# GpSimd weighs the full quads and makes the down pieces' high parts; two more quads split; a ring of three for split products; a reordered preamble

### What is the reference?

```python
h = _layernorm(x) * (1 + ca) + sa
x = x + ga * _L0_attn_ref(h, ...)      # preamble: rmsnorm, in_w, two depthwise convolutions, gate, out_w
h = _layernorm(x) * (1 + cb) + sb
# mixture
logits = h @ router_w.T + expert_bias
probs = sigmoid(logits)
top_w, top_idx = top_k(probs, 8)
combine[t, top_idx] = 2.5 * top_w / (sum(top_w) + 1e-9)
h1 = silu(einsum('th,eih->eti', h, w_gate))          # 160 experts, INTER = 64
h1w = h1 * combine.T[:, :, None]
routed = einsum('eti,ehi->th', h1w, w_down)
x = x + gb * (routed + silu(h @ w_gate_shared.T) @ w_down_shared.T)
```

### What was edited?

GpSimd weighs quads 4, 6, 8, 10, 14 and 16 and makes the high parts of down pieces 2 to 9. Quads 12 and 18 become halved; their extra half pieces of weights go where gate pieces 0 and 1 were. The ring of split products has three places; `win_h`, `win_l`, `s_h` and `s_l` of the preamble now live in its third place. In the preamble some operations trade places: the low parts of `win` and `hnT` go ahead of `gmat`, the products for `wz` come behind the values, `zsel` is made behind `rstd2` and by another operation, the bias row of the router is made earlier, and the dummy matmuls (`spin`) are spread otherwise.

```diff
-GRING = 2
+GRING = 3
+HALVED_EVEN = (12,18)
 def full(quad):
-    return quad % 2 == 0
+    return quad % 2 == 0 and quad not in HALVED_EVEN
...
-POOLED = EARLY[7:]
+SPLITS = with_halves(ORDER)
+POOLED = [i for i in SPLITS if i >= GPIECES and i not in EARLY[:7]]
+ACTED = [i for i in SPLITS if i not in POOLED]
+POOL_WEIGHS = [quad for quad in range(SPREAD, QUADS) if full(quad)]
+POOL_AFTER = {i: after - 4 for after, i in [(after, k) for _, after, piece in LATER for k in with_halves([piece])]}
...
+        win_h, win_l = g_h[:, GRING - 1, 0:2 * DI], g_h[:, GRING - 1, 2 * DI:]
+        s_h, s_l = (g_l[:, GRING - 1, i * ML * T:(i + 1) * ML * T].rearrange("p (m t) -> p m t", m=ML) for i in range(2))
...
# SyncE
                 if k >= CRING:
-                    sp.wait_ge(s["gm"], quad - CRING + 1)
+                    sp.wait_ge(*weighed(quad - CRING))
...
# GpSimd
-            g.memset(cwx[:], 0.0).then_inc(s["cx_const"], 1)
-            g.tensor_copy(idf16[:], idf[:]).then_inc(s["cx_const"], 1)
-            g.tensor_copy(zsel[:].rearrange("p (c i a) -> p c i a", c=8, a=2),
...
             pool.wait_ge(s["ve2_set"], 1)
             g.tensor_tensor(rstd2[:], ve2[:], mhalf[:, 0:NT], ALU.pow).then_inc(s["rstd2_set"], 1)
-            for i in POOLED:
+            g.tensor_scalar(zsel[:].rearrange("p (c i a) -> p c i a", c=8, a=2),
+                            v("sel", 0, 16).rearrange("p (c o a) -> p c o a", c=8, o=1).broadcast_to([P, 8, INTER, 2]),
+                            1.0, None, ALU.mult).then_inc(s["cx_const"], 1)
+            g.memset(cwx[:], 0.0).then_inc(s["cx_const"], 1)
+            g.tensor_scalar(idf16[:], idf[:], 1.0, None, ALU.mult).then_inc(s["cx_const"], 1)
+            def split_hi(i):
                 pool.wait_ge(*loaded(i))
+                if i >= PIECES:
+                    pool.wait_ge(s["up_ps"], 4 * (i - PIECES) + 4)
                 g.tensor_scalar(high(i), staged(i), ES, None, ALU.mult).then_inc(s["w_hi_pool"], 1)
+            todo = list(POOLED)
+            split_hi(todo.pop(0))
+            split_hi(todo.pop(0))
+            for quad in POOL_WEIGHS:
+                k = quad - SPREAD
+                pool.wait_ge(s["s_done"], 2 * quad + 2)
+                pool.wait_ge(ld_c[k % CRING], 16 * (k // CRING + 1))
+                g.tensor_tensor(s_slot(quad), s_slot(quad), c_all[:, k % CRING], ALU.mult).then_inc(s["gm_pool"], 1)
+                while todo and POOL_AFTER[todo[0]] <= quad:
+                    split_hi(todo.pop(0))
+            for i in todo:
+                split_hi(i)
...
# VectorE, preamble
-            dve.wait_ge(s["fold1_ps"], 1)
+            dve.wait_ge(s["win_hi"], 1)
+            e.tensor_tensor(win_l[:, DI:], winf[:, DI:], win_h[:, DI:], ALU.subtract).then_inc(s["win_lo"], 1)
+            dve.wait_ge(s["hnT_hi"], 1)
+            e.tensor_tensor(hnT[:, 1, :], TB[:, 0:TH], hnT[:, 0, :], ALU.subtract).then_inc(s["hnT_lo"], 1)
+            dve.wait_ge(s["fold1_ps"], 2)
             dve.wait_ge(s["gz_set"], 1)
             e.tensor_copy(gmat[:]...
...
# VectorE, mixture
             for quad in range(QUADS):
-                weigh(quad)
+                if quad not in POOL_WEIGHS:
+                    weigh(quad)
                 if quad >= 1 and not full(quad - 1):
                     lo(quad - 1)
...
# TensorE, preamble
-            spin(7, CV)
+            spin(4, CV)
...
-            spin(12, CV)
+            spin(6, CV)
...
-            spin(3, CV)
+            for q in range(ML):
+                last = mm(Y[:, P:P + DI + 1], m("hbT", q * P, P), m("pw", q * (DI + 1), DI + 1), start=(q == 0), stop=(q == ML - 1))
+            last.then_inc(s["fold1_ps"], 1)
...
-            spin(8, CV)
+            spin(18, CV)
...
# TensorE, down
                 else:
                     k = HALVED.index(quad)
-                    half = down_piece(piece)
+                    half = down_piece(piece) if quad % 2 else first_half(quad)
```

More of the change, by code:

```diff
@@ L102, in down_piece, with first_half, piece_of @@
     return GPIECES + i
+def first_half(quad):
+    return PIECES + HALVED_EVEN.index(quad)
+def piece_of(i):
+    return i if i < PIECES else down_piece(HALVED_EVEN[i - PIECES] // 2)
 EARLY = [gate_piece(0), down_piece(0), gate_piece(1), gate_piece(2), gate_piece(3), down_piece(1), gate_piece(4),
          down_piece(2), down_piece(3)]
-POOLED = EARLY[7:]
 LATER = [(3, 3, gate_piece(5)),
@@ L125, with with_halves @@
 ORDER = EARLY + [i for _, _, i in LATER]
+def with_halves(pieces):
+    out = []
+    for i in pieces:
+        out += [first_half(quad) for quad in HALVED_EVEN if down_piece(quad // 2) == i] + [i]
+    return out
+SPLITS = with_halves(ORDER)
[3 more added lines that the diff above has]
+POOL_AFTER = {i: after - 4 for after, i in [(after, k) for _, after, piece in LATER for k in with_halves([piece])]}
 BEFORE_C = 17
@@ L131, in splits_at @@
 def splits_at(step):
-    return [i for at, _, i in LATER if at == step]
+    return [i for at, _, i in LATER if at == step and i in ACTED]
 def hi_step(quad):
@@ L141, in split_after @@
 def split_after(quad):
-    return EARLY_AFTER.get(quad, []) + [i for _, after, i in LATER if after == quad]
+    return with_halves(EARLY_AFTER.get(quad, []) + [i for _, after, i in LATER if after == quad])
 def build(nc, x, halo_d, hmask, vecs, mats, wmod_d, outT_d, ones2_d, isym_d, frow_d, rsgT, idf_d, w_d, out):
@@ L168, in build @@
         vec = sb("vec", [P, NV])
-        win_h, win_l = sb("win_h", [P, 2 * DI], F16), sb("win_l", [P, 2 * DI], F16)
         idf = sb("idf", [P, P])
@@ L213, in build @@
         zsel = sb("zsel", [P, 8 * P], F16)
-        s_h, s_l = sb("s_h", [P, ML, T], F16), sb("s_l", [P, ML, T], F16)
         rsg_s = sb("rsg_s", [P, E + P])
@@ L251, in build @@
             "rr_hi rr_lo rsg_hi rsg_sc rsg_lo sdw_set lg_ps pr_set mx_set sm_set sme_set rs_set pn_set rp_set cw_set cT_ps cT_set cx_const cx_set cb_ps c_out "
-            "sh_ps ss_set w_hi w_hi_pool w_lo up_ps s_done gm hi_set lo_set dn_ps y_set yT_ps fin out_st"
+            "sh_ps ss_set w_hi w_hi_pool w_lo up_ps s_done gm gm_pool hi_set lo_set dn_ps y_set yT_ps fin out_st"
         ).split()}
@@ L275, in loaded @@
         def loaded(i):
-            k = ORDER.index(i)
+            k = ORDER.index(piece_of(i))
             return ld_w[k % LRING], 16 * (k // LRING + 1)
         def staged(i):
+            if i >= PIECES:
+                at = (piece_of(i) - GPIECES) * WCOLS
+                return wd32[:, at:at + HALF]
             if i >= GPIECES:
@@ L291, in high @@
         def high(i):
+            if i >= PIECES:
+                at = (i - PIECES) * 2 * WCOLS
+                return wg16[:, at:at + HALF]
             if i >= GPIECES:
@@ L296, in low @@
         def low(i):
+            if i >= PIECES:
+                at = (i - PIECES) * 2 * WCOLS + WCOLS
+                return wg16[:, at:at + HALF]
             if i >= GPIECES:
@@ L301, in done_splits, with weighed @@
         def done_splits(i):
-            return ORDER.index(i) + 1
+            return SPLITS.index(i) + 1
+        def weighed(quad):
+            if quad in POOL_WEIGHS:
+                return s["gm_pool"], POOL_WEIGHS.index(quad) + 1
+            return s["gm"], len([k for k in range(quad + 1) if k not in POOL_WEIGHS])
         def gate_pair(u):
@@ L324, in _ @@
             sp.dma_start(mat[:, NHA:NIN], block_of(mats, NHA, NIN)).then_inc(s["ld_mat"], 16)
+            sp.dma_start(frow[:], frow_d).then_inc(s["ld_frow"], 16)
             sp.dma_start(mat[:, NIN:NFUSE], block_of(mats, NIN, NFUSE)).then_inc(s["ld_in"], 16)
@@ L328, in _ @@
             sp.dma_start(mat[:, NFUSE:NM], block_of(mats, NFUSE, NM)).then_inc(s["ld_fuse"], 16)
-            sp.dma_start(frow[:], frow_d).then_inc(s["ld_frow"], 16)
             sp.dma_start(wmod[:, 2 * D:], block_of(wmod_d, 2 * D, 6 * D)).then_inc(s["ld_wm1"], 16)
@@ L458, in _ @@
             g.tensor_tensor(rsg_l[:], rsg_s[:], rsg_h[:], ALU.subtract).then_inc(s["rsg_lo"], 1)
-            g.memset(cwx[:], 0.0).then_inc(s["cx_const"], 1)
-            g.tensor_copy(idf16[:], idf[:]).then_inc(s["cx_const"], 1)
-            g.tensor_copy(zsel[:].rearrange("p (c i a) -> p c i a", c=8, a=2),
-                          v("sel", 0, 16).rearrange("p (c o a) -> p c o a", c=8, o=1).broadcast_to([P, 8, INTER, 2]))\
-                .then_inc(s["cx_const"], 1)
             pool.wait_ge(s["ve2_set"], 1)
             g.tensor_tensor(rstd2[:], ve2[:], mhalf[:, 0:NT], ALU.pow).then_inc(s["rstd2_set"], 1)
-            for i in POOLED:
+            g.tensor_scalar(zsel[:].rearrange("p (c i a) -> p c i a", c=8, a=2),
[4 more added lines that the diff above has]
+            def split_hi(i):
                 pool.wait_ge(*loaded(i))
+                if i >= PIECES:
+                    pool.wait_ge(s["up_ps"], 4 * (i - PIECES) + 4)
                 g.tensor_scalar(high(i), staged(i), ES, None, ALU.mult).then_inc(s["w_hi_pool"], 1)
+            todo = list(POOLED)
```

(61 more changed lines are left out.)

### What did one profiled run look like?

The page is one execution under the profiler, slowest core; times in us unless marked ns, Lnnn a source line. Parts: engine busy times, 40 slices in busy tenths (PEclk is TensorE's granted clock), DMA queues, the critical chain, the costliest instruction groups (busy, mean ns, idle before and its releaser), DMA issues.

```text
span 95.4 us, 1852 instructions; the slowest of 8 cores (92.7 to 95.4 us)
## 1 busy us (share of the span) xinstructions
PE 88.2 (92%) x665; PEld 71.7 (75%) x665; DVE 78.2 (82%) x143; ACT 65.0 (68%) x120; POOL 20.9 (22%) x52
## 2 busy tenths in 40 slices
PE   5999999998659998999999999999999999998980
PEld 3589756887545956877889888888988888886760
DVE  4537999997978699988999995996989699969531
ACT  2457594699996879899984949969687886040410
POOL 5192958992985000000000000000000000000000
PEclk9999999999966999999999999999999999999999
DMA  1578999999999999707913949999866482640001
GB/s 54 145 200 234 362 306 316 335 297 328 338 328 297 330 318 333 290 3 189 417 60 144 392 136 356 287 249 326 309 227 220 155 232 95 218 187 0 0 3 55
DMA packets 7403, 21.63 MB, mean 227 GB/s; under 512 B 1049, under 2 KB 2146, under 8 KB 7394
## 3 DMA queue, kind: packets, MB, share of 16 engines
q1 hardware_dynamic: 7234, 21.38, 69.4%
q10 hardware_dynamic: 160, 0.14, 0.4%
HBM read 21.25 MB, written 0.26 MB: 226 GB/s over the span
## 4 chain that ended last, share of the span: by engine, by line
PE 69%; DVE 15%; issue 6%; POOL 5%; ACT 2%; POOLq 0%; DVEq 0%
PE bank L1091 16%; PE bank L875 13%; PE bank L877 12%; PE bank L876 12%; DVE g_l L837 1%; DVE s_all L825 1%; DVE s_all L829 1%; PE bank L1038 1%; DVE wg L638 1%; PE spread L977 1%; PE spread L882 1%; ACT g_h L606 1%; PE spread L1132 1%; PE spread L981 1%; PE spread L984 1%
## 5 line engine op out<-in xcount | busy, mean ns | idle before, releaser
L590 ACT ACTIVATE s_all<-bank 128x512 f32<-128x512 f32 x40 | 23.0, 599 | 7.4 <-PE bank L877 6.5
L875 PE MATMUL bank<-x_h,wg 128*128 128x256 f16 x80 | 21.9, 273 | 0.0
L877 PE MATMUL bank<-x_l,wg 128*128 128x256 f16 x80 | 21.8, 273 | 0.0
L876 PE MATMUL bank<-x_h,wg 128*128 128x256 f16 x80 | 21.8, 273 | 0.0
L829 DVE TENSOR_TENSOR s_all<-s_all,c_all 128x1024 f32<-128x1024 f32 x16 | 19.5, 1219 | 0.8 <-DMA c_all<-combine 0.8
L1091 PE MATMUL bank<-s_all,wd 128*128 128x256 f32 x80 | 18.9, 379 | 0.0
L837 DVE SCALAR_TENSOR_TENSOR g_l<-s_all,g_h 128x1024 f16<-128x1024 f32 x10 | 12.2, 1224 | 5.3 <-ACT g_h L606 5.2
L1091 PEld LDWEIGHTS bank<-s_all,wd 128*128 128x128 f32 x80 | 14.5, 190 | 1.7
L606 ACT ACTIVATE g_h<-s_all 128x1024 f16<-128x1024 f32 x10 | 10.5, 1051 | 7.2 <-DVE s_all L829 7.2
L875 PE MATMUL bank<-g_h,wd_h 128*128 128x256 f16 (+1 forms) x40 | 10.5, 267 | 0.6 <-DVE g_l L837 0.6
L638 DVE SCALAR_TENSOR_TENSOR wg<-wg 128x1024 f16<-128x1024 f32 x9 | 11.0, 1218 | 0.0
(11 more groups left out here) (290 smaller groups left out, 140.9 us busy)
## 6 DMA issues: line engine op xcount, KB each, us to landing
c_all<-combine SPq DMA_DIRECT2D x16, 512.0 KB, 5.4
wg<-w_dram SPq DMA_DIRECT2D x10, 512.0 KB, 6.7
wd<-w_dram SPq DMA_DIRECT2D x10, 512.0 KB, 6.5
s_all<-mats_dram SPq DMA_DIRECT2D x1, 513.0 KB, 5.8
s_all<-mats_dram SPq DMA_DIRECT2D x2, 256.0 KB, 6.4
rsd<-rsgT_dram SPq DMA_DIRECT2D x1, 288.0 KB, 9.2
s_all<-wmod_dram SPq DMA_DIRECT2D x1, 256.0 KB, 6.5
c_all<-outT_dram SPq DMA_DIRECT2D x1, 192.0 KB, 6.6
```

Source lines behind the costliest of these rows:

```text
L590: a(s_slot(quad, duo % 2 * 2 * T, 2 * T), U[duo % URING][:], ACT.Silu, scale=1.0 / ES).then_inc(s["s_done"], 1)
L875: mm(dst, lh, rh, start=start, stop=False)
L876: mm(dst, ll, rh, start=False, stop=False)
L877: return mm(dst, lh, rl, start=False, stop=stop)
```

### What were the times without the change?

| | |
|---|---|
| time, median of 3 runs | 97.49 us (97.35 to 100.17) |
| profiled execution: its time | 97.16 us |
| its span, slowest core (core 2) | 95.4 us (cores 92.7 to 95.4) |
| busy PE / DVE / ACT / POOL | 88.2 / 78.2 / 65.0 / 20.9 us |
| PE busy from 40 to 85 us | all of it; from 85 to 90 4.72 of 5 us, from 90 to the end 2.53 of 5.4 us |
| POOL busy after 30 us | 0 |
| granted clock of 25 to 30 us, core 2 | 0.71; cores 1 and 3 to 7 have 1.000 over their whole spans |
| last five weighings on DVE begin at | 78.23 (quad 15), 79.96 (16), 82.84 (17), 84.81 (18), 87.08 (19) us |
| GpSimd's CAST of `zsel`, 128x1024 | 24.62 to 25.66 us |

### Did it help?

New time over old: 1.101, so slower.

The change made the kernel slower: 108.0 us median (106.62 to 109.09, 4 runs) against 97.47 us (97.35 to 100.17, 4 runs), a ratio of 1.101 with a 95% interval of 1.091 to 1.111. The profiled execution took 107.54 us, with a span of 105.7 us on its slowest core, core 5 (101.5 to 105.7 us over the cores).

What follows compares the result with a forecast made beforehand. It took TensorE, busy from 40 to 85 us, and then a 3.6 us tail on VectorE, ScalarE and a transfer as bounds. Gains of 2.9 + 0.8 + 0.8 - 0.3 = 4.2 us gave 93.3 us, range 91.6 to 95.6 us.

Steps and rivals of the forecast that it cites:

- TensorE stands for 3.6 us of the tail, from the end of quad 18's down product to the last low part, and 2.9 us of it come back: End of the mixture: VectorE, ScalarE and quad 19's late combine-weight transfer cost TensorE 3.6 us; relieving VectorE returns 2.9 us.
- the forecast's own sum: Whole kernel: 2.9 us tail, 0.8 us split quads, 0.8 us preamble, less 0.3 us interference, gives 4.2 us gained.
- VectorE gets 3.5 us less work, at a price of 0.3 us for two engines in each other's way: Mixture: six weighings leave VectorE, two low parts and two half pieces come, 3.5 us less; GpSimd-VectorE interference costs 0.3 us.
- its unfavourable case: Mixture: both engines slow by a fifth, VectorE stays late, ring held, only preamble gains: about 96.5 us; no separate chance given.
- GpSimd weighs in about 2.9 us, soon after Silu, near 70 us: Mixture, quad 16: GpSimd weighs in four times 0.73 us from near 70 us, so quad 19's transfer lands early.
- Two more split quads give 0.8 us on TensorE: Mixture, TensorE: a full quad costs 1.73 us, a halved one 1.31 us; two more halved give 0.8 us.
- The preamble gives 0.8 us: Preamble: the 0.74 us 128x2 operation ending with GpSimd's `zsel` cast shrinks and the values start sooner, gaining 0.8 us.
- The one term read from a row: Preamble: the 128x2 tile's 0.74 us, ending as GpSimd's cast of `zsel` does, should shrink.

### Why was the prediction wrong?

The forecast was 93.3 us, faster; the kernel took 108.0 us. The main cause: while GpSimd multiplies two tensors from SBUF, a two-input operation of VectorE stands still until GpSimd has finished, and VectorE had no time to spare: in the kernel before, its last low part ended 0.14 or 0.15 us before TensorE began the down product that needs it, on every core. Six idle products of that kind, added to the kernel before with nothing waiting for them, cost 6.8 us (104.41 against 97.64 us), and 18 memsets that kept GpSimd busy as long cost nothing (97.47 against 97.66 us).

- *TensorE stands for 3.6 us of the tail, from the end of quad 18's down product to the last low part, and 2.9 us of it come back.* This step failed: the product was taken for another. TensorE and VectorE (last line) at the end of the kernel before, on its slowest core:

```profile
85.14 1.89 PE L1091 MATMUL bank<-s_all,wd 128*128 128x256 f32 x8
87.31 0.27 PE L875 MATMUL bank<-g_h,wd_h 128*128 128x256 f16 x1 [0.28 <-DVE g_l L837]
88.62 1.89 PE L1091 MATMUL bank<-s_all,wd 128*128 128x256 f32 x8
90.79 0.22 PE L875 MATMUL bank<-g_h,wd_h 128*128 128x128 f16 x1 [0.28 <-DVE g_l L837]
```
```profile
85.95 1.22 DVE L837 SCALAR_TENSOR_TENSOR g_l<-s_all,g_h 128x1024 f16<-128x1024 f32 x1
```

  The product that ends at 87.03 us is quad 16's. The halved quad 17 follows as soon as its low part is there, at 87.31, then quad 18 at 88.62 and quad 19 at 90.79. TensorE stood for 0.28 + 0.28 = 0.6 us, not for 3.6, and on the seven other cores its timeline has no gap there. So at most 0.6 us could come back; with it in place of 2.9 the forecast's own sum gives 95.6 us. That TensorE's last down product has to wait for VectorE's last low part was right, before and after.
- *VectorE gets 3.5 us less work, at a price of 0.3 us for two engines in each other's way.* This is the step that turned a gain into a loss. The work did move, but VectorE's busy time rose from 78.2 to 88.3 us. Its two-input operations grew by 14.8 us, 11.6 of them under GpSimd's six weighings, the rest beside its high parts. The forecast had no source for its 0.3 us, and even its unfavourable case had the engines share, each "a fifth" slower; the trace shows one stopped outright, an operation of 1.22 us taking 3.38. With the weighings given back to VectorE, and the rest of the change kept, the kernel took 100.19 us.
- *GpSimd weighs in about 2.9 us, soon after Silu, near 70 us.* The duration was right (2.44 us), the place wrong: quad 16 was weighed at 86.21 us. The ring of three couples the engines: GpSimd's transfer for quad 14 waited for VectorE's weighing of quad 11, and that for quad 16 for quad 13.
- *Two more split quads give 0.8 us on TensorE.* The 0.8 us of TensorE's time was added to the sum as if VectorE could keep up, but each split quad gives VectorE more work, 3.8 us for the two. With neither task on GpSimd, the stretch from the first weighing to the end took 59.9 us, against 58.4 before, and TensorE waited for VectorE's low parts for 2.2 us of it (0.6 us or nothing before): 1.5 us lost. Part of that may be due to the ring of three and the moved buffers, which were not tried alone.
- *The preamble gives 0.8 us.* The one term read from a row came true: the 128x2 operation that took 0.74 us beside GpSimd's cast took 0.17 us on every core once `zsel` was made behind it. But the 128x128 operation that follows it closely, and now runs beside the making of `zsel`, took 1.06 us on every core, where it had taken 0.34 to 0.71. And the preamble as a whole lost 1.8 us on average (first weighing at 37.3 us, before 35.4). Four cores did a group of four 32-bit products (`hb` by `pw`) in 2.08 us and the other four in 1.14, where before all eight had taken 1.03; on core 5 the granted clock was 0.56 over 10 to 20 us, where the slowest core before had 1.00. On core 1, where that group ran at full rate, the first weighing began at 34.69 us, 0.7 us ahead of the mean of the kernel before, so the new order may pay. With nine of the twelve dummy matmuls dropped from the first ten microseconds put back, that group took 1.14 us on all eight cores of the profile, and that execution took 105.55 us, but the median of four stayed at 107.78 us. The cause of the late starts is left open. On five of eight cores the chain of waits now runs through the transfer of the fuse bias row, on which TensorE waits earlier than it did, but core 1, which started first, is one of the five, and the slowest core is not; this was not tried by itself.

The account, from the means over the cores before rounding: 8.1 us in the mixture, of which 6.4 came back with the weighings, 0.2 more with the high parts, and 1.5 stay with the two split quads and the rest of the change; and 1.8 us at the start. That is 10.0 of the 10.5 us between the medians. The shares depend on the order in which things are taken back (the high parts alone gave 2.7 us), and the start counts for more on the core that sets the time: the slowest core lost 2.9 us at the start and 7.4 in the mixture.

The forecast held a hint: the 0.74 us operation of VectorE in the preamble, which ended within 0.03 us of GpSimd's cast, was taken as a small gain for the preamble, and not as a reason to ask whether the two engines exclude each other elsewhere.

### What carries over to other kernels?

Before work goes from VectorE to GpSimd, look at what both read. If VectorE's operations beside it have two SBUF inputs and GpSimd's has two as well, the work is not moved but put in line, and at GpSimd's pace: 2.4 us on GpSimd to spare 1.2 us on VectorE. An idle copy of the planned instruction in the old kernel, on dead data and with nothing waiting for it, tells the price in one run, and a memset in its place is the control. A saving on one engine counts only where that engine is the limit: two split quads were to save TensorE 0.8 us, and the kernel that kept them without GpSimd's tasks was 1.5 us longer in the mixture. And before a wait at the end is priced, read how long the engine stood, and before which product: here it was 0.6 us, not 3.6.

### What did the runs show of the hardware?

- A VectorE operation with two SBUF inputs that meets a GpSimd operation with two waits for its end and then takes 1.08 us (128x1024) or 0.54 us (128x512). This held to 0.01 us in all the pairs shown here.
- GpSimd waits too: a product of 2.36 us at its shortest took up to 3.37 us where VectorE was already in an operation.
- One-input GpSimd work (128x512, f32 to f16) stretches VectorE's operation only from 1.22 to 1.62 us, and is itself stretched from 1.49 to as much as 2.58 us. Write-only GpSimd work (a memset of 952 ns) does nothing to these operations of VectorE (1221 and 1223 ns).
- That is not all that the two engines do to each other. In the kernel before, a VectorE operation of 128x2 with one input, of 0.17 us elsewhere, took 0.73 or 0.74 us on all eight cores and ended 0.03 us behind GpSimd's cast of `zsel`, which has one input too. So one-input work can block as well; which forms do was not tried.
- TensorE seems to run at half rate at times while the record of its granted clock shows full: on core 7 of the changed kernel the `hb` and `pw` group took 2.08 us at 13.42 us with a recorded 1.00, and the 128x264 products behind it followed each other every 0.22 us, on core 1 every 0.11. On core 5 the record agrees (0.50 from 12 to 16 us). The Trainium skill, "TensorE: Matmul & The Clock Gate", section "Part 1: The HAM clock gate", names 1.2 and 2.4 GHz as the two levels; the 2.08 and 1.14 us of the same four matmuls are near that ratio.
